# SyncE's queue in another order, GpSimd's row work by tile, and one block of scores moved, in an adaLN block with linear attention and a top-2 router

## The diff under test

Four things are changed.

- **SyncE**: the send of the inverted denominators comes first in a step, then the x load, the copies to the heads, the gate, the write of x1 to `out`, the modulation rows, the denominators to memory and back, and last the two row writes.
- **GpSimd, x plus bias**: four instructions of one tile instead of one; it may not start before the slots of the batch two before are made (`slots_on`). In the tail it stands behind the weights' gate, so a wait for the gate's load is added there.
- **GpSimd, rows**: `row_h` does four products and then four sums, one tile each, with the counts of `h2_on` adapted.
- **TensorE**: the first block of scores of a batch stands at the end of the step in which it is the front batch, ahead of the list product; before, only the last batch had it there.

```diff
+                if attend:
+                    rden_to_dram(attend)
                 if early:
                     load_x(early)
+                if attend:
+                    rden_to_heads(attend)
                 if front:
                     load_ga(front)
-                if attend:
-                    rden_to_dram(attend)
+                if route:
+                    x1_to_out(route)
+                if attend:
                     load_mod(attend)
-                    rden_to_heads(attend)
                 if front and not is_last(front):
                     den_to_dram(front)
+                    den_by_rows(front)
                 if route:
                     sp.wait_ge(S["row_on"], 2 * (route.n + 1))
                     rows_h(route)
                     rows_gate(route)
-                    x1_to_out(route)
-                if front and not is_last(front):
-                    den_by_rows(front)
...
+                wait(gp, S["slots_on"], b.n - 1)
                 wait(gp, S["xhat_on"], TILES * (b.n - 1))
                 wait(gp, x1_out[b.p], 16 * b.h)
-                gp.tensor_tensor(x1[b.p][:, :, :], x_sb[b.p][:, :, :],
-                                 bo_g[:, :].unsqueeze(1).to_broadcast([P, TILES, D]), ALU.add)\
-                    .then_inc(S["xb_on"], 1)
+                for t in range(TILES):
+                    ins = gp.tensor_tensor(x1[b.p][:, t, :], x_sb[b.p][:, t, :], bo_g[:, :], ALU.add)
+                ins.then_inc(S["xb_on"], 1)
...
-                shape = [P, TILES, D]
-                gp.tensor_tensor(h2[:, :, 0:D], xhat[:, :, :],
-                                 mod_all[b.p][:, 1, :].unsqueeze(1).to_broadcast(shape), ALU.mult)\
-                    .then_inc(S["h2_on"], 1)
-                gp.wait_ge(S["h2_on"], b.n + 1)
-                gp.tensor_tensor(h2[:, :, 0:D], h2[:, :, 0:D],
-                                 mod_all[b.p][:, 0, :].unsqueeze(1).to_broadcast(shape), ALU.add)\
-                    .then_inc(S["row_on"], 1)
+                for t in range(TILES):
+                    gp.tensor_tensor(h2[:, t, 0:D], xhat[:, t, :], mod_all[b.p][:, 1, :], ALU.mult)\
+                        .then_inc(S["h2_on"], 1)
+                for t in range(TILES):
+                    gp.wait_ge(S["h2_on"], TILES * b.n + t + 1)
+                    ins = gp.tensor_tensor(h2[:, t, 0:D], h2[:, t, 0:D], mod_all[b.p][:, 0, :], ALU.add)
+                ins.then_inc(S["row_on"], 1)
...
             def tail(a, r):
+                gp.wait_ge(ga_in[a.p], 16 * (a.h + 1))
                 gate_weights(a)
...
-                wait(act, S["h2_on"], b.n)
+                wait(act, S["h2_on"], TILES * b.n)
...
                     first_step(front)
+                    scores(front, 0)
                     return
...
-                if attend:
-                    scores(attend, 0)
                 if front:
...
                 if attend:
                     numerator(attend, 3)
-                if is_last(front):
+                if front:
                     scores(front, 0)
                 if route:
                     pe.wait_ge(S["v_on"], 4 * front.n + 4)
                     route_lists(route)
```

## Baseline

| | |
|---|---|
| three runs | 465.63, 465.53 and 461.29 us, median 465.53 |
| the profiled execution | 464.27 us, its span 462.5 us |
| TensorE busy | 389.3 us (84%), mean granted clock 0.941 |
| VectorE busy | 339.4 us (73%) |
| GpSimd busy | 230.8 us (50%) |
| ScalarE busy | 205.5 us (44%) |

### Its profile

One profiled execution on the slowest core, in us unless ns is written; L12 is line 12 of the kernel. 1 busy time (PEld: TensorE's weight loads), 2 busy tenths in 40 slices (PEclk: granted clock), 3 DMA queues, 4 the chain that ended last, 5 costly groups with the idle time before them and its releaser, 6 DMA issues.

```text
span 462.5 us, 9610 instructions
## 1 busy us (share of the span) xinstructions
PE 389.3 (84%) x3390; PEld 307.6 (67%) x3390; DVE 339.4 (73%) x877; ACT 205.5 (44%) x343; POOL 230.8 (50%) x233
## 2 busy tenths in 40 slices
PE   3696979999899989969978999997239999999981
PEld 0553757767676767757756777776129889888871
DVE  6573683998799789979979779987934666666540
ACT  1664335634643553544463464235106444444520
POOL 4223150472390581373365246174255888888664
PEclk9999889989989989999998999999558999999996
DMA  8203203204404402510620520537348788777644
GB/s 237 83 0 76 87 0 94 54 3 145 141 0 145 130 13 90 161 34 9 198 74 0 159 79 2 173 125 229 108 108 260 139 207 217 184 184 164 96 46 45
DMA packets 40868, 49.70 MB, mean 107 GB/s; under 512 B 6409, under 2 KB 33034, under 8 KB 40834
## 3 DMA queue, kind: packets, MB, share of 16 engines
q1 hardware_dynamic: 33666, 36.55, 25.7%
q0 software_dynamic: 7168, 12.72, 14.0%
HBM read 31.84 MB, written 17.42 MB: 106 GB/s over the span
## 4 chain that ended last, share of the span: by engine, by line
PE 41%; DVE 18%; issue 15%; DMA 9%; POOL 8%; ACT 3%; SPq 3%; POOLq 1%; DVEq 0%; ACTq 0%
DVE sT L1625 4%; PE bank L1386 4%; PE quad L1386 3%; PE quad L1388 3%; PE quad L1387 3%; PE bank L1154 3%; PE bank L1388 3%; PE bank L1387 3%; PE quad L1122 3%; DMA out<-x 2%; DMA rden_rows<-rden_flat 2%; POOL x L607 2%; PE bank L1069 2%; PE bank L1182 2%; SPq L453 2%
## 5 line engine op out<-in xcount | busy, mean ns | idle before, releaser
L1625 DVE TENSOR_TENSOR sT<-quad,causal 128x1024 f32<-128x1024 f32 x64 | 74.8, 1210 | 1.5 <-PE quad L1122 1.5
L711 POOL DMA_INDIRECT out<-x,tok_i x32 | 53.9, 1685 | 17.4 <-issue 10.9
L607 POOL TENSOR_TENSOR x<-x_sb,bo_g 128x1024 f32<-128x1024 f32 x8 | 18.9, 2366 | 61.6 <-DMA out<-x 61.4
L700 POOL DMA_INDIRECT xg<-token_rows,tok_i x32 | 35.6, 1111 | 23.5 <-DVE tok_i L1914 11.9
L1122 PE MATMUL quad<-q_bd,kT 32*128 32x256 f32 x512 | 41.6, 404 | 6.7 <-DVE sT L1625 5.0
L1154 PE MATMUL bank<-sT,v_pad 128*32 128x128 f32 x1024 | 44.4, 297 | 0.0
L1386 PE MATMUL bank<-w_hi,in_hi 128*128 128x256 f32 x128 | 37.0, 289 | 6.0 <-DVE in_lo L1930 6.0
L1182 PE MATMUL bank<-wog,oT 128*128 128x256 f32 x128 | 34.3, 390 | 8.8 <-DVE oT L1615 8.8
L961 ACT ACTIVATE in_hi<-quad 128x512 fp32r<-128x512 f32 x32 | 19.1, 598 | 46.8 <-PE quad L1388 45.6
L1388 PE MATMUL bank<-w_lo,in_hi 128*128 128x256 f32 x128 | 36.2, 283 | 0.0
L1387 PE MATMUL bank<-w_hi,in_lo 128*128 128x256 f32 x128 | 36.2, 283 | 0.0
(11 more groups left out here) (225 smaller groups left out, 1005.6 us busy)
## 6 DMA issues: line engine op xcount, KB each, us to landing
x_sb<-x SPq DMA_DIRECT2D x8, 512.0 KB, 3.6
token_rows<-mod_all SPq DMA_DIRECT2D x8, 512.0 KB, 4.3
out<-x SPq DMA_DIRECT2D x8, 512.0 KB, 5.1
w_sb<-w1T SPq DMA_DIRECT2D x8, 512.0 KB
w_sb<-w2T SPq DMA_DIRECT2D x8, 512.0 KB
token_rows<-h SPq DMA_DIRECT2D x7, 528.0 KB, 3.1
rden<-rden_rows SPq DMA_DIRECT2D x56, 64.0 KB, 2.3
mod_all<-mod_rows SPq DMA_DIRECT2D x8, 384.0 KB, 4.4
```

The lines of the kernel that those rows point to most:

```text
L607: gp.tensor_tensor(x1[b.p][:, :, :], x_sb[b.p][:, :, :], bo_g[:, :].unsqueeze(1).to_broadcast([P, TILES, D]), ALU.add)\
L700: gp.indirect_dma_start(out=xg[q][:, t, :], out_offset=None, in_=rows, in_offset=bass.IndirectOffsetOnAxis(ap=tok_i[:, 0, at:at + 1], axis=0),
L711: gp.indirect_dma_start(out=out_rows, out_offset=bass.IndirectOffsetOnAxis(ap=tok_i[:, 1, at:at + 1], axis=0), in_=y_sb[q][:, t, :], in_of ...
L1625: v.tensor_tensor(sT[t % 2][:, 8 * a:8 * (a + 1), :].rearrange("p (r s) i -> p r (s i)", s=2), quad[:, 2 * a:2 * a + 2, :].rearrange("p r ...
```

## A guess before measuring

Bound: the VectorE-TensorE exchange plus VectorE's waits for denominators. Four loop steps of 35.2 us plus 3.4 us of clock give 144.2 against 149.9, 5.7 less; 458.6 profiled, forecast 459.0 us, own range 455 to 463, overall 451 to 465.

## Measured

Faster: a run takes 1.5% less time than it did.

The changed kernel takes 456.18 us (median of four runs, 454.97 to 458.25). The kernel before, run beside it, took 464.29 us. The ratio is 0.9845, with a 95% interval of 0.9804 to 0.9887: faster by 1.1 to 2.0%. The profiled execution took 458.25 us around a span of 456.5 us, the longest of the four.

A forecast was written before the change was run, and what follows sets the result against it.

The forecast's parts named there:

- SyncE's order: SyncE, loop steps: the send follows the inversion at 188.4 instead of 191.28, copies 2.9 us earlier; later row writes cost nothing.
- both waits: VectorE, step 5: the inversion's 0.63 us for denominators from memory and the first normalise's 2.27 us for inverted ones both go.
- The hold and the tiles of x plus bias: GpSimd: x plus bias takes 3.0 us instead of 2.36, ends at 189.2, before the copies can go; costs nothing.
- the 2.4 us that I had in hand: Margin of x plus bias in step 5: from 2.4 us of delay on it moves the copies one for one.
- Scores: TensorE: a 1.15 us block moves ahead of the list product; between 0.35 lost and 0.80 won, taken as 0.2 lost.
- Row work by tile: GpSimd: 5.8 us of row work, 1.0 more; VectorE's first scan stands 0.7 us at most instead of 2.1.
- What is late next: TensorE's denominators: ready for them at 23.4 us after the inversion, GpSimd at 25.3; new wait about 2 us, step 35.2 us.
- The clock: TensorE, loop: slow stretches behind the wait for GpSimd cost 1.7 us in two of four steps, 3.4 us in all.
- The sum: Loop steps 144.2 us against 149.9, 5.7 less; steps 2 and 7 together 0; 458.6 profiled, 459.0 forecast.
- The first, GpSimd not late: Loop steps: GpSimd is 1 us earlier, only the VectorE and TensorE exchange holds; 12.4 us go, 452 us; chance 0.20.
- The second, the clock: Loop: half-rate stretches in all four steps cost 6.8 us, or tiles or copies run slower; 462 us, no change; chance 0.25.
- The scan that waits for all tiles: VectorE's scan waits up to 5.8 us at the lock instead of 2.1; slower, 475 us at 5.8; chance 0.06.

The follow-up runs named there:

- one kernel: The changed kernel with q times kcum ahead of the first layernorm on GpSimd, row work by single tiles; ratio 0.9760 to the kernel before.
- the other: The changed kernel with GpSimd's row work last, behind second layernorm, q times kcum and first layernorm; ratio 0.9844 to the kernel before.
- The kernel with halves: The changed kernel with row work in two products and two sums of two tiles each, instead of single tiles; 447.32 us, ratio 0.9642 to the kernel before.

## Afterwards

### Why the prediction was right

The forecast was 459.0 us; 456.2 were measured, inside the forecast's own range and faster by more than 1%. By its steps:

*SyncE's order: right, and shown.* The send came 0.18 us behind the inversion (0.1 forecast), both waits went, and nothing that was moved back was waited for. Order alone gives 0.9857, all but the order 0.9990. One term was mis-sized without harm: the copies, 3.18 us behind the send "as now", came 1.48 us behind it.

*The hold and the tiles of x plus bias: wrong.* "Cost nothing" looked at one thing alone, whether x plus bias ends in time for the x load to be issued ahead of the copies. It does, though of the 2.4 us that I had in hand next to nothing is left: x plus bias ends at 186.10, the x load is issued at 186.27 and the copies right behind it at 186.87, since the send lands so much sooner. But the hold puts x plus bias beside VectorE's carry, and whole it costs 1.6 us a step there; the tiles that I booked as 0.64 us of extra work are what takes this away. Two errors cancelled. I had the rule and used it for the scan alone: the Trainium skill (SBUF — State Buffer, "Who interferes with whom") says that a VectorE instruction with two inputs in SBUF, or a cast, can be shut out for the whole of a GpSimd instruction. The carry (0.17 us by itself, 2.02 beside x plus bias) and the cast (0.16 and 1.48) agree.

*Scores: right as a small thing.* 0.2 us lost a step was forecast; no difference was measured.

*Row work by tile: the mechanism right, its price on GpSimd nearly right, the sign of its worth left open.* I wrote that GpSimd "pays for both scans in either kernel", and it does, 0.8 to 0.9 us each: in the kernel before in two tiny instructions behind the row work, with whole rows under the new order in the sum and in one of them, with tiles inside the row work (7.4 us, of which 8 x 0.73 = 5.8 are its own). From the start of the row work to the end of q times kcum the tiles cost 0.9 us against whole rows (12.2 and 11.3 us), where I had booked 1.0. In this kernel they are worth nothing: 0.9777 without, 0.9845 with. A step at full clock is even 0.2 us shorter with them (34.6 to 34.7 against 34.8 to 34.9 us). What whole rows gain goes with the clock of the profiled executions, 0.99 against 0.96 over the loop and 1.00 against 0.90 from 250 to 300 us.

*What is late next: right, 0.6 us too long.* TensorE was to come 23.4 us after the inversion and GpSimd to be ready at 25.3. TensorE came at 23.4 (209.49 - 1.38 - 184.66) and GpSimd was ready at 24.7, since the row work started 12.50 us after the inversion, not 12.78, and the rest followed 0.3 us faster. So the wait was 1.4 us, not 2, and a step at full clock 34.6 instead of 35.2. That the wait is a true bound is only half shown: taking it away gave 0.9760 in one kernel and nothing, 0.9844, in the other, and in the first one's trace the full clock went with it.

*The clock: the size in the loop about right, the cause not.* Two of four steps were 1.6 and 2.3 us longer, 3.9 against 3.4 forecast. That is not the clock's price alone: step 4 also waited 0.7 us longer than step 5 at the denominators, and step 3 did not wait there at all. But I put the stretch "behind the wait for GpSimd". Of three such waits one was followed by a fall (step 4); steps 5 and 6 kept 1.00 behind 1.38 us; and step 3 fell with no wait, after 14.00 busy us of 14. The rule that I had weighed there (the Trainium skill, TensorE: Matmul & The Clock Gate, "HAM oscillation": waits again and again bring throttling again; the waits of the page's own case are longer), as I read it, would have had all of them fall. The kernel with halves does the same work in step 3 with 13.58 busy us of 14 and keeps 1.00. Being fully busy is not enough either: the changed kernel was busy without a gap from 187.6 to 208.0 us and kept 1.00. What decides stays open.

*The sum.* The loop was to win 5.7 us and won 8.0 from inversion to inversion. Steps 2 and 7 were set at 0 together; 1.4 us were won ahead of the loop and 3.7 lost in step 7, beside a long stretch at half clock that no term of mine held. 458.6 was forecast for a profiled execution and 458.25 measured: closer than its terms, since these errors cancel, and that is luck.

*The rivals.* The first, GpSimd not late, did not happen here; with halves it nearly does, and beats its 452 us. The second, the clock, came in half, as the forecast had it. The scan that waits for all tiles did not happen: a waiting scan gets in between tiles that are queued back to back, at 1.39 to 1.80 us.

### What to carry to other kernels

In a queue that issues in order, put first what another engine waits for soonest; the new order was the whole gain here, though its moves were not tried one by one. Before moving a long GpSimd instruction, look at what VectorE does at its new place, down to the smallest sum or cast, and cut it in pieces if something on the path stands there. How finely to cut has a best value between the engine that is shut out and the engine that gets the extra instructions: try halves before quarters. Here halves beat quarters by 2%, of which a third is shorter steps and the rest goes with the clock.

### What was not expected of the hardware

A VectorE sum of 128x8 bf16 numbers and a cast of 128x8 each took as long as what was left of the GpSimd instruction beside it: 2.02 us instead of 0.17, 1.48 instead of 0.16. It goes the other way too: beside a scan of VectorE a GpSimd instruction of 128x1 or 128x4 took 0.9 us longer than alone (1.27 and 1.14 us). TensorE's clock fell to the lower level after a stretch of 14 us without any idle time (0.53 over the 7 us behind it), and stayed at 1.00 in a kernel that left 0.4 us idle in the same stretch, and behind 20.4 us without any idle time in another step. No run told apart whether that gap or something else decided it.
